# Output projection in two parts, value projection in two wide groups, and a new order of the projections

### Which function is being tuned?

```python
x = jnp.einsum('btki,oik->bto', xb, conv_w) + conv_b + xb.mean(axis=2)
x = (x - mu) * jax.lax.rsqrt(var + EPS) * ln_gamma + ln_beta
...
q, k, v = jnp.split(inputs @ W_qkv, 3, axis=-1)
score = jnp.einsum('bihd,bjhd->bijh', q, k) / D ** 0.5
wmat = jax.nn.softmax(masked_score, axis=2)
out = jnp.einsum('bijh,bjhd->bihd', wmat, v).reshape(b, l, H * D)
return out @ W_out
...
top1 = jnp.argmax(probs, axis=-1)
for i in range(E):
    h = jnp.einsum('bsd,df->bsf', x, w1[i]) + b1[i]
    a, g = jnp.split(h, 2, axis=-1)
    y = jnp.einsum('bsh,hd->bsd', a * jax.nn.sigmoid(g), w2[i]) + b2[i]
    out = out + jnp.where((top1 == i)[..., None], y, 0.0)
...
h = tok(x)
h = h + attn(_layernorm(h, axis=-1))
h = h + ffn(_layernorm(h, axis=-1))
```

### What was edited?

The output projection is computed as two sums over four head pairs each: `out1` for the batch in hand, in the iterations six and seven, which VectorE adds into `h1`, and `out2` for the batch before. The value projection works on two groups of 512 columns rather than four of 256, with three matmuls for each instead of three for each 256. The table `UNITS` has a new order. The scale and shift of the token norm move from GpSimd (two operations behind VectorE's normalisation) to VectorE, fused into six operations. GpSimd's subtraction for a chunk of expert weights also waits until VectorE has masked the first tile of the next head pair (even chunks) or has divided its first head (odd chunks). The statistics and normalisation of the output rows come one iteration later.

```diff
@@ -31,7 +31,9 @@
 LP = L + 1
 H, HD = 16, 64
 NP = H // 2
-NG = NP // 2
+NG = 2
+GP = NP // NG
+GD = GP * 2 * HD
 HID = 1024
 E = 8
 SLOT = 128
...
@@ -57,17 +59,17 @@
 
 
 UNITS = [
-    [[("q", 1, 0)], [("k", 1, 0), ("q", 2, 0), ("v", (0, 2), 0)], [("k", 2, 0)]],
-    [[("wout", 0, -1)], [("wout", 1, -1)], [("wout", 2, -1)]],
-    [[("q", 3, 0), ("conv", 0, 1)], [("k", 3, 0)], [("conv", 1, 1), ("conv", 2, 1)]],
-    [[("q", 4, 0), ("v", (1, 0), 0)], [("k", 4, 0), ("v", (1, 1), 0)], [("q", 5, 0), ("v", (1, 2), 0)]],
-    [[("nT2", 0, -1), ("v", (2, 0), 0), ("nT2", 1, -1)], [("k", 5, 0), ("nT2", 2, -1)], [("v", (2, 1), 0)]],
-    [[("q", 6, 0), ("v", (2, 2), 0)], [("k", 6, 0)], [("logits", 0, -1), ("v", (3, 0), 0)]],
-    [[("q", 7, 0), ("k", 7, 0)], [("v", (3, 1), 0), ("nT", 0, 1)], [("v", (3, 2), 0), ("nT", 1, 1), ("nT", 2, 1)]],
-    [[("rank", 0, -1)], [("q", 0, 1), ("k", 0, 1)], [("v", (0, 0), 1), ("v", (0, 1), 1)]],
+    [[("q", 1, 0)], [("k", 1, 0), ("v", (0, 2), 0)], [("q", 2, 0), ("conv", 0, 1)]],
+    [[("k", 2, 0), ("out2", 0, -1)], [("conv", 1, 1)], [("out2", 1, -1)]],
+    [[("q", 3, 0)], [("out2", 2, -1), ("k", 3, 0)], [("conv", 2, 1)]],
+    [[("q", 4, 0)], [("k", 4, 0), ("v", (1, 0), 0)], [("v", (1, 1), 0)]],
+    [[("q", 5, 0)], [("k", 5, 0), ("v", (1, 2), 0)], [("nT2", 0, -1), ("nT2", 1, -1), ("nT2", 2, -1)]],
+    [[("q", 6, 0)], [("k", 6, 0)], [("logits", 0, -1), ("out1", 0, 0)]],
+    [[("q", 7, 0), ("out1", 1, 0)], [("k", 7, 0), ("out1", 2, 0)], [("nT", 0, 1), ("nT", 1, 1), ("nT", 2, 1)]],
+    [[("rank", 0, -1), ("q", 0, 1)], [("k", 0, 1)], [("v", (0, 0), 1), ("v", (0, 1), 1)]],
 ]
 ORDER = [u for pair in UNITS for place in pair for u in place]
-PER_BATCH = {"q": NP, "k": NP, "v": NG * NT, "wout": NT, "nT2": NT, "conv": NT, "nT": NT,
+PER_BATCH = {"q": NP, "k": NP, "v": NG * NT, "out1": NT, "out2": NT, "nT2": NT, "conv": NT, "nT": NT,
              "logits": 1, "rank": 1}
 N_AUX = 3
 
...
@@ -129,7 +131,7 @@
 
         qq = sb("qq", [128, 2, LP])
         kk = sb("kk", [128, 2, LP])
-        vv = sb("vv", [TP, 2, NT, D])
+        vv = sb("vv", [TP, NG, NT, GD])
         probs = sb("probs", [TP, 4, 2 * L])
         probsT = sb("probsT", [TP, 2, 2 * L])
         attention_end = cursor[0]
...
@@ -337,16 +340,6 @@
         def steps_of(s):
 
             return [not isinstance(s, int) or 0 <= s + k < N_SLOTS for k in (-1, 0, 1, 2)]
-
-        def scale_shift(engine, bb):
-
-            engine.wait_ge(normed, nth(bb, 2, 0))
-            engine.tensor_tensor(z[:, :, :], z[:, :, :],
-                                 gam[0:TP, :].unsqueeze(1).to_broadcast([TP, NT, D]), ALU.mult).then_inc(affine, 1)
-            engine.wait_ge(affine, nth(bb, 2, 0))
-            o = (bb % 2) * (NT * D)
-            engine.tensor_tensor(h1[:, bass.ds(o, NT * D)].rearrange("p (t d) -> p t d", t=NT), z[:, :, :],
-                                 bet[0:TP, :].unsqueeze(1).to_broadcast([TP, NT, D]), ALU.add).then_inc(affine, 1)
 
         N_CONST = 10
 
...
@@ -517,6 +510,12 @@
 
                 for k in ks if 0 in rels else ():
                     pool.wait_ge(chunk_hi_made, b * N_CHUNKS + (k + 1))
+                    stand_alone(pool)
+                    p = k // 2 + 1
+                    if k % 2 == 0:
+                        pool.wait_ge(masked, nth(b, NT * H, NT * 2 * p))
+                    else:
+                        pool.wait_ge(probs_ready, nth(b, H, 2 * p))
                     i = k % N_SPLIT
                     pool.tensor_tensor(raw[:, i, :].bitcast(F32R), raw[:, i, :], raw_hi[:, i, :].bitcast(F32),
                                        ALU.subtract).then_inc(chunk_lo_made, 1)
...
@@ -526,18 +525,15 @@
                 if first:
                     low_half_q(0)
                     low_half_q(1)
-                split(b, (0, 1, 2), rels)
+                split(b, (0, 1, 2, 3), rels)
                 if -1 in rels:
                     pool.wait_ge(veps_out, nth(b - 1, 1, 0))
                     pool.tensor_tensor(rstd[:, 2, :], veps[:, 2, :], halfs[0:TP, :], ALU.pow).then_inc(rstd_out, 1)
-                split(b, (3, 4), rels)
                 if 1 in rels:
                     pool.wait_ge(veps_made, nth(b + 1, 2, 0))
                     pool.tensor_tensor(rstd[:, 0, :], veps[:, 0, :], halfs[0:TP, :], ALU.pow).then_inc(rstd_made, 1)
-                split(b, (5, 6), rels)
-                if 1 in rels and not first:
-                    scale_shift(pool, b + 1)
-                split(b, (7, 8), rels)
+                split(b, (4, 5), rels)
+                split(b, (6, 7), rels)
                 if 1 in rels:
                     pool.wait_ge(veps_made, nth(b + 1, 2, 1))
                     pool.tensor_tensor(rstd[:, 1, :], veps[:, 1, :], halfs[0:TP, :], ALU.pow).then_inc(rstd_made, 1)
...
@@ -613,7 +609,7 @@
                 elif kind == "k":
                     copy(kk[:, index % 2, :], src[:, 0:LP]).then_inc(k_taken, 1)
                 elif kind == "v":
-                    copy(vv[:, index[0] % 2, index[1], :], src[0:TP, 0:D]).then_inc(v_taken, 1)
+                    copy(vv[:, index[0], index[1], :], src[0:TP, 0:GD]).then_inc(v_taken, 1)
                 elif kind == "nT":
                     copy(nT_hi[:, :, index * TP:(index + 1) * TP],
                          src[:, 0:2 * TP].rearrange("p (c t) -> p c t", c=2)).then_inc(nT_hi_taken, 1)
...
@@ -783,16 +779,21 @@
                     V.tensor_tensor(u[:, index, :], src[0:TP, 0:D], bias[0:TP, :], ALU.add).then_inc(conv_taken, 1)
                     ve.wait_ge(conv_taken, nth(bb, NT, index))
                     V.bn_stats(st6[:, 0, index, :], u[:, index, :]).then_inc(stats_made, 1)
-                elif kind == "wout":
+                elif kind == "out1":
+
+                    h = h1[:, bass.ds((bb % 2) * (NT * D) + index * D, D)]
+                    V.tensor_tensor(h, src[0:TP, 0:D], h, ALU.add).then_inc(out1_taken, 1)
+                elif kind == "out2":
 
                     if index == 0:
 
                         if not (isinstance(bb, int) and bb == 0):
                             ve.wait_ge(rows_sent, bb * (NT * 16))
                     o = (bb % 2) * (NT * D) + index * D
+                    ve.wait_ge(out1_taken, nth(bb, NT, index))
                     V.tensor_tensor(rowbuf[:, index, D:2 * D], src[0:TP, 0:D], h1[:, bass.ds(o, D)], ALU.add)\
-                        .then_inc(wout_taken, 1)
-                    ve.wait_ge(wout_taken, nth(bb, NT, index))
+                        .then_inc(out2_taken, 1)
+                    ve.wait_ge(out2_taken, nth(bb, NT, index))
                     V.bn_stats(st6[:, 2, index, :], rowbuf[:, index, D:2 * D]).then_inc(stats_out, 1)
                 elif kind == "logits":
                     V.tensor_tensor(lg[:, :, :], src[0:TP, 0:NT * E].rearrange("p (t e) -> p t e", t=NT),
...
@@ -818,6 +819,20 @@
                     last = V.tensor_scalar(dst[:, t, 0:D], src(t), mv[:, which, t, 0:1], rstd[:, which, t:t + 1],
                                            ALU.subtract, ALU.mult)
                 return last
+
+            def affine_norm(bb):
+
+                for t in range(NT):
+                    last = V.scalar_tensor_tensor(out=z[:, t, :], in0=u[:, t, :], scalar=mv[:, 0, t, 0:1],
+                                                  in1=gam[0:TP, :], op0=ALU.subtract, op1=ALU.mult)
+                last.then_inc(normed, 1)
+                ve.wait_ge(normed, nth(bb, 2, 0))
+                ve.wait_ge(rstd_made, nth(bb, 2, 0))
+                for t in range(NT):
+                    last = V.scalar_tensor_tensor(out=h1[:, bass.ds((bb % 2) * (NT * D) + t * D, D)], in0=z[:, t, :],
+                                                  scalar=rstd[:, 0, t:t + 1], in1=bet[0:TP, :],
+                                                  op0=ALU.mult, op1=ALU.add)
+                last.then_inc(affine, 1)
 
             def choose(bb):
 
...
@@ -896,10 +911,7 @@
                     if 0 in rels:
                         divide(2 * p, b)
                     if p == 3 and 1 in rels:
-                        ve.wait_ge(rstd_made, nth(b + 1, 2, 0))
-                        normalise(z, lambda t: u[:, t, :], 0).then_inc(normed, 1)
-                        if 0 not in rels:
-                            scale_shift(ve, b + 1)
+                        affine_norm(b + 1)
                     if p == 7 and 0 not in rels and 1 in rels:
                         low_halves(range(4, 6))
                     if p == 5 and 1 in rels:
...
@@ -917,9 +929,9 @@
                     for un in units_of(places[2], rels):
                         take(un, b)
 
-                    if p == 1 and -1 in rels:
+                    if p == 2 and -1 in rels:
                         norm_stats(2, b - 1, stats_out, nth(b - 1, NT, NT - 1), veps_out)
-                    if p == 2 and -1 in rels:
+                    if p == 3 and -1 in rels:
 
                         ve.wait_ge(rstd_out, nth(b - 1, 1, 0))
```

(54 more changed lines are left out.)

### What did one profiled run look like?

How to read it: one execution, slowest core, us unless ns; L and a number is a source line. 1 busy time by engine, 2 the same in 40 slices (tenths; PEclk the granted TensorE clock), 3 DMA queues, 4 the chain that set the end, 5 groups by cost and what they waited for, 6 DMA issues and landing times. The chain is left out here.

```text
span 1023.0 us, 23599 instructions
## 1 busy us (share of the span) xinstructions
PE 935.0 (91%) x6482; PEld 790.1 (77%) x6483; DVE 727.2 (71%) x2340; ACT 506.6 (50%) x1497; POOL 255.0 (25%) x228
## 2 busy tenths in 40 slices
PE   4698999999999999999999999972999999999996
PEld 2577887787787787878788778751888888888885
DVE  4678688778678778868768877755566666666674
ACT  3557657647657556756665766720222222222221
POOL 3436134224124224124223422211010110110111
PEclk9899999999999999999999999995999999999998
DMA  7147546235245344443533524457856478882110
GB/s 276 63 148 247 164 124 216 61 125 203 71 128 174 107 143 129 153 124 123 184 93 123 185 84 134 155 201 303 328 196 254 171 288 319 327 300 78 41 34 6
DMA packets 73786, 168.33 MB, mean 165 GB/s; under 512 B 11435, under 2 KB 33714, under 8 KB 70648
## 3 DMA queue, kind: packets, MB, share of 16 engines
q1 hardware_dynamic: 56448, 146.15, 41.0%
q0 software_dynamic: 8064, 13.26, 4.3%
q10 hardware_dynamic: 9208, 8.21, 2.8%
HBM read 104.00 MB, written 64.55 MB: 165 GB/s over the span
## 5 line engine op out<-in xcount | busy, mean ns | idle before, releaser
L630 ACT ACTIVATE probs<-probs,nmax 125x125 f32<-125x125 f32 (+2 forms) x384 | 188.4, 495 | 17.9 <-DVE nmax L861 16.4
L521 POOL TENSOR_TENSOR raw<-raw,raw_hi 128x512 fp32r<-128x512 f32 x96 | 125.1, 1305 | 259.3 <-ACT raw_hi L586 259.1
L872 DVE TENSOR_SCALAR probs<-probs,rinv 125x125 f32<-125x125 f32 (+2 forms) x384 | 151.4, 451 | 7.5 <-issue 3.0
L686 ACT ACTIVATE sg<-gs 128x512 f32<-128x512 f32 x62 | 39.2, 632 | 198.9 <-DVE gs L1080 198.9
L586 ACT ACTIVATE aT_hi<-pv 128x375 fp32r<-128x375 f32 x64 | 31.1, 485 | 182.9 <-PE pv L1272 182.9
L1124 PE MATMUL aux<-nT_hi,wq_hi 128*128 128x376 f32 x256 | 96.1, 375 | 5.6 <-ACT n2T L586 3.8
L573 POOL DMA_INDIRECT out_rows<-yo,ids x31 | 30.3, 976 | 283.2 <-DVE yo L1099 274.4
L1272 PE MATMUL pv<-probsT,vv 125*64 125x375 f32 (+2 forms) x768 | 96.5, 385 | 0.7 <-DVE probsT L877 0.7
L1124 PE MATMUL aux<-ew,actT_hi 128*128 x496 | 95.7, 291 | 0.4 <-DVE ys L1092 0.4
L1272 PEld LDWEIGHTS pv<-probsT,vv 125*64 125x64 f32 x768 | 50.0, 137 | 52.7 <-issue 42.8
L1124 PE MATMUL aux<-nT_hi,wq_lo 128*128 128x376 f32 x256 | 86.2, 337 | 0.0
(11 more groups left out here) (214 smaller groups left out, 2611.5 us busy)
## 6 DMA issues: line engine op xcount, KB each, us to landing
raw<-in_w SPq DMA_DIRECT2D x96, 256.0 KB, 3.6
expert_w_hi<-raw_hi SPq DMA_DIRECT2D x96, 256.0 KB, 2.0
expert_w_lo<-raw SPq DMA_DIRECT2D x96, 256.0 KB, 2.4
ew<-expert_w_hi SPq DMA_DIRECT2D x8, 3072.0 KB
ew<-expert_w_lo SPq DMA_DIRECT2D x8, 3072.0 KB
ew<-in_b SPq DMA_DIRECT2D x8, 1024.0 KB
xT_in<-in_xT SPq DMA_DIRECT2D x8, 750.0 KB, 4.9
hs<-token_rows ACTq DMA_DIRECT2D x31, 130.0 KB
```

What stands on the lines that cost most here:

```text
L521: pool.tensor_tensor(raw[:, i, :].bitcast(F32R), raw[:, i, :], raw_hi[:, i, :].bitcast(F32), ALU.subtract).then_inc(chunk_lo_made, 1)
L630: last = nc.scalar.activation(s, s, ACT.Exp, bias=nmax[:, h % 4, t:t + 1], scale=-1.0, accum_out=rsum[:, h % 4, t:t + 1])
L686: nc.scalar.activation(sg[:, j, :], gs[:, j, :], ACT.Sigmoid).then_inc(gated, 1)
L872: last = V.tensor_scalar(s, s, rinv[:, h % 4, t:t + 1], None, ALU.mult)
```

### How long did it take before?

| what | value |
|---|---|
| time, median of three | 1028.33 us |
| time of the profiled execution | 1024.78 us |
| its span | 1023.0 us |
| TensorE matmuls busy | 935.0 us (91%) |
| TensorE weight loads busy | 790.1 us (77%) |
| VectorE busy | 727.2 us (71%) |
| ScalarE busy | 506.6 us (50%) |
| GpSimd busy | 255.0 us (25%) |
| mean granted TensorE clock | 0.974 |

### What was expected?

The prediction took TensorE to set the pace in the attention stage; -15 (idle time), -3 (fewer matmuls) and +4 (VectorE's added work) summed to -14 us, giving 1014 us, range 996 to 1028.

### Did it help?

New time over old: 0.983, so faster.

The kernel after takes 1008.06 us (median of four, 1007.19 to 1008.67) against 1026.22 us of the kernel before on the same chip: a ratio of 0.983, 95% interval 0.981 to 0.985, 18.2 us less. The profiled executions have spans of 1023.0 us before and 1006.6 us after, 16.4 us apart.

What follows compares the result with a forecast made beforehand.

Steps and rivals of the forecast that it cites:

- TensorE sets the pace, and the new order takes about half of its idle time: Attention stage: TensorE busy 472.9 of 500 us; of 35 us idle over the stage, 15 go.
- The heavy iterations: Attention stage: one head pair iteration carries five projections, the next only the output projection; the new order evens them.
- 36 fewer value matmuls a batch give 3 us: Value projection: one 512-column matmul replaces two of 256, 36 fewer a batch, saving 3 us in all.
- the 10 ns for each instruction: Value projection: saving counted per matmul removed, as durations overlap and columns stay the same.
- VectorE's added work costs 4 us of its 21: Attention stage: additions and fused operations add 2.6 us a batch, 21 us in all; slack hides all but 4.
- the strongest way to the other side: Fourth iteration: VectorE's added work delays copies TensorE needs, no idle time goes; about 1049 us; slower by over 0.5%: 0.12.
- GpSimd's new waits are off the path: GpSimd's subtractions: moved to where VectorE reads PSUM, off the path; no time charged.

### Why was the prediction right in sum and wrong in its parts?

The forecast was 1014 us, 14 us faster, and the kernel came out 18.2 us faster. The sum held, and in part by luck: of its three terms (-15 for idle time of TensorE, -3 for fewer matmuls, +4 for VectorE's added work) the last two were both wrong and nearly cancel.

- **TensorE sets the pace, and the new order takes about half of its idle time (forecast 15 us of 35).** Right in size: idle 27.1 us in 500 before and 16.3 after, 10.8 us less, or 14 us over the 650 us at which the stage was estimated. The rest of the 18.2 us was counted as busy time, 1.22 of the 3.17 us that a batch in mid stage gained. The main cause of the measured outcome is this new order together with the new waits of GpSimd's subtractions: with these two and scale and shift left on GpSimd, the kernel took 1007.3 us, ratio 0.982, the whole gain; with the fused operations in place of the waits it took 1011.2 us, ratio 0.987. But the order is not worth this alone: with the other parts undone it took 1016.2 us against 1023.9, 7.7 us. The heavy iterations shrank as forecast (the second and third from 24.6 to 19.6 us), but TensorE had not been idle in them. The idle time was in the first, fifth and seventh iteration (1.3, 1.6 and 0.9 us of a batch), and with the order alone it went from the first and seventh, while the fifth grew from 9.4 us to between 11.7 and 12.7: TensorE waited 2.03 to 2.05 us there in each batch for VectorE's late masking. Behind four of these six waits its granted clock also fell, which cost 0.8 to 1.0 us each, by an estimate from the fifth iterations with and without it some 3.7 us in all.
- **36 fewer value matmuls a batch give 3 us.** They give nothing: with the same products in two halves of 256 columns the kernel took 1007.3 us, and a batch 78.64 us against 78.66. That columns and not instructions cost here was argued right; the 10 ns for each instruction were too many.
- **VectorE's added work costs 4 us of its 21.** The wrong step: the added work was summed from durations of operations undisturbed by GpSimd, and how long one lasts here depends on what GpSimd does. The normalisation fused with the scale took 819 ns on average where the plain one took 408 (the fused one's median is 480, a subtraction of GpSimd beside it makes up to 1508), the divisions fell from 574 to 410 ns, and VectorE's busy time of a batch fell by 1.4 us. The new waits in turn moved a subtraction onto the normalisation of `n` (the layer norm ahead of the projections), whose mean rose from 407 to 686 ns. What the added work costs hangs on its place. In the old order it made the kernel 15 us slower (1039.5 us), which is the strongest way to the other side as it was named, VectorE's block in the fourth iteration in front of copies that TensorE waits for (11.43 us instead of 9.62; some 3.5 of the 15 us came in the first iteration of two batches, where VectorE stood idle without a wait that the profile names). In the new order without the waits it gained 5 us (1016.2 to 1011.2, the value projection being worth nothing), because GpSimd's scale and shift (1.85 and 1.82 us) no longer hold the operations in front of the masking; the falls of the clock went with them, and they were part of these 5 us. Beside the waits it made no difference that these runs can measure (1007.3 and 1008.1 us, on different chips): most batches became 0.4 to 0.7 us shorter, and two became 0.7 us longer, by idle time of VectorE in the middle of a masking.
- **GpSimd's new waits are off the path.** The step that failed. A subtraction of 1.3 us holds VectorE's operations from SBUF to SBUF until it ends (a normalisation of 0.41 us took 1.36 us beside one), so where it runs is a matter of VectorE's path. With the new order and scale and shift on GpSimd, the waits (with the value projection, worth nothing) took the kernel from 1016.2 to 1007.3 us, 9 us (two chips; against the kernel before on the same chip the ratios are 0.992 and 0.982). The masking came 4.13 us into the fifth iteration instead of 5.08, and the clock did not fall. In the old order the same waits cost 10 us (1033.9 us against 1023.9), because there they pushed GpSimd's scale and shift later, onto divisions that stood right in front of the masking of the fifth iteration.

Why the same parts change sign: TensorE waits once per iteration for VectorE to mask the scores and once for the copies of the transposed probabilities. Each part moves a block of 1 to 3 us on VectorE across these two points, in the fourth and fifth iteration, where the norm's work stands. The sum of the parts measured alone, +10 for the waits, +15 for scale and shift and -8 for the order, says +17 us; together they are -18.

Open: whether the even table or the output projection in two parts makes the order's share was not tried apart. Nor was the old order tried with the waits and the fused operations together; alone, each was slower there, but the waits cost time by pushing GpSimd's scale and shift, and the fused operations take just these away, so what both give without the new order is not known. Why VectorE stands idle for 2.4 to 3.1 us in the first iteration of two batches of every kernel with the new order (1.3 to 1.5 us in the kernel before and in that with the waits alone) is not known either; where it falls into the masking it costs 1.4 us a time in the new order. The first scores of the kernel after come 2.8 us later, and in the other kernels they start between 35.4 and 39.5 us, which I cannot put down to a part.

### What carries over to other kernels?

Before moving work between VectorE and GpSimd, or shifting it in time on either, look in the timeline for VectorE's SBUF-to-SBUF operations that are far longer than their median, and see what stands behind them on the path; an operation of GpSimd off the path can still hold VectorE in front of a masking or copy that TensorE needs. Aim such operations at VectorE's reads of PSUM, which they did not slow here (maskings of 544 ns with a GpSimd operation beside them and of 543 ns without). Parts of such a change do not add: two that were slower alone (by 10 and 15 us) were harmless or a gain beside the third, so a part's worth is measured next to the others.

### What did the runs show of the hardware that was not expected?

With the new order alone, TensorE's wait of 2.04 us was followed by a fall of its clock. The busy times of that kernel, in three stretches (TensorE, weight loads, VectorE, ScalarE, GpSimd, granted clock):

```profile
314.00:318.00 4.00, 1.96 (x13) 1.82 (x13) 4.00 (x17) 1.84 (x8) 0.63 (x1) 0.96 0.88 293
318.00:322.00 4.00, 4.00 (x24) 4.00 (x23) 1.23 (x6) 3.32 (x12) 0.00 (x0) 0.61 0.32 100
322.00:326.00 4.00, 3.87 (x31) 2.41 (x30) 3.70 (x17) 2.26 (x7) 0.95 (x2) 1.00 0.00 0
```

TensorE was idle for half of the first stretch; in the next one it was busy throughout at a mean granted clock of 0.61, so most of it at the lower of its two levels (1.2 of 2.4 GHz). Matmuls of 256 columns before the wait and in that stretch:

```profile
309.40 0.28 PE L1146 MATMUL aux<-wq_hi,nT_lo 128*125 128x256 f32 x1
309.52 0.28 PE L1146 MATMUL aux<-wq_hi,nT_hi 128*125 128x256 f32 x1
...
319.02 0.41 PE L1146 MATMUL aux<-wq_lo,nT_hi 128*125 128x256 f32 x1
319.24 0.42 PE L1146 MATMUL aux<-wq_hi,nT_lo 128*125 128x256 f32 x1
```

They start 0.22 us apart instead of 0.12. In the next batch the same wait came, the clock stayed at 1.00 and the fifth iteration took 11.74 us instead of 12.56, so the lower clock cost about 0.8 us in the first. Of the six batches of the loop four had the fall (fifth iterations of 12.74, 12.71, 12.56 and 12.70 us) and two had none (11.74 us both). In the kernel before a wait of 2.10 us, at 629 us, had no fall behind it; one of 2.12 us at the same place had one in each of the two kernels that were slower than before. A short wait of TensorE can thus cost more than its own length, and does not always.

GpSimd itself lost little in these collisions: its subtraction took 1.28 us alone and 1.45 us where VectorE's fused operations ran into it, while three of these took 2.29 us instead of 1.27.
